# Spreading the preparation of ternary FFN weights over a cross-attention kernel

## What was changed

The FFN work is put at other steps; no operation is added or removed. The sums of magnitudes of units 0 to 3 go from scoring steps 0 to 3 into projection rounds 2 and 3 on ScalarE, and those of units 10 and 11 go from VectorE to ScalarE. VectorE's `thresholds` stand at steps 0, 12 and 24, each the first of eight steps with one half-operation apiece. Loads and TensorE's totals move with them.

```diff
@@ -610,12 +610,14 @@
             split(pe, 2)
             for b in range(B):
                 score(b, b, [knT[v][:, :, b * L:(b + 1) * L] for v in range(2)], L)
+            pe.wait_ge(lo_done, splits_before(3) + 1)
+            totals(0)
             for b in range(B):
                 for j in range(CPB):
                     pe.wait_ge(key_lo, CPB * b + j + 1)
                     score(2 + CPB * b + j, b, kv[j % 2], CH)
-                    if b == 0 and j == 4:
-                        totals(0)
+                    if b and j == CPB - 1:
+                        totals(2)
                 transpose_probs(b, 0, (0,))
                 transpose_probs(b, 0, (1,))
                 weigh(b, 0, (0,))
@@ -625,8 +627,8 @@
                     if u + 1 < PU:
                         transpose_probs(b, u + 1)
                     weigh(b, u)
-                    if u == (7, 2)[b]:
-                        totals(1 + b)
+                    if b == 0 and u == 3:
+                        totals(1)
                     if b and u == 5:
                         acc_transposes(0)
 
@@ -823,10 +825,10 @@
 
         @block.scalar
         def _(act):
-            def magnitudes(j):
+            def magnitudes(j, nth):
                 act.wait_ge(w_loaded[j % 4], 16 * (j // 4 + (2 if j % 4 in (1, 2) else 1)))
-                if j:
-                    act.wait_ge(ffn_abs, j)
+                if nth:
+                    act.wait_ge(ffn_abs, nth)
                 nc.scalar.activation(spare, wst[:, j % 4, :], ACT.Abs, accum_out=asum[:, j:j + 1]).then_inc(ffn_abs, 1)
 
             def weight_high(place, loaded, dst):
@@ -892,9 +894,18 @@
             round_act(act, 1)
             act.wait_ge(full, fulls_before(2))
             weight_high(2, 16, w0)
-            round_act(act, 2)
+            round_act(act, 2, (0, 1))
+            act.wait_ge(inits, 1)
+            magnitudes(3, 0)
+            round_act(act, 2, (2,))
+            magnitudes(0, 1)
+            round_act(act, 2, (3,))
             keys_high(0, 0)
-            round_act(act, 3)
+            round_act(act, 3, (0,))
+            magnitudes(1, 2)
+            round_act(act, 3, (1, 2))
+            magnitudes(2, 3)
+            round_act(act, 3, (3,))
             keys_high(0, 1)
             for b in range(B):
                 for j in range(CPB):
@@ -903,19 +914,14 @@
                         keys_high(b, j + 1)
                     if j == CPB - 1:
                         values_high(b, 0)
-                    if g < 4:
-                        act.wait_ge(inits, 1)
-                        magnitudes(g)
-                    if g == 7:
-                        load_unit(4)
+                    if g in (3, 5, 7):
+                        load_unit((g + 5) // 2)
+                    if g in (16, 18, 20):
+                        load_unit(g // 2 + 1)
                     if g == 18:
-                        load_unit(8)
-                    if g == 20:
-                        load_unit(9)
-                        magnitudes(8)
-                    if g == 22:
-                        load_unit(10)
-                        magnitudes(9)
+                        magnitudes(8, 8)
+                    if g in (20, 21, 22):
+                        magnitudes(g - 11, g - 11)
                 exponent(b, 0, (0,))
                 probs_high(b, 0, (0,))
                 exponent(b, 0, (1,))
@@ -934,10 +940,10 @@
                         values_high(b, 1, (1,))
                     if u + 2 < PU:
                         exponent(b, u + 2)
-                    if g in (9, 10, 11):
-                        load_unit(g - 4)
-                    if g == 24:
-                        load_unit(11)
+                    if g == 9:
+                        load_unit(7)
+                    if g == 15:
+                        load_unit(8)
                     if b and u == 1:
                         act.wait_ge(wo_loaded, 16)
                         nc.scalar.copy(wo[0], wo_raw[:, :, :]).then_inc(wo_hi, 1)
@@ -1185,33 +1191,12 @@
                                                in1=tern[:, :], op0=ALU.is_gt, op1=ALU.subtract, saturate=False).then_inc(ffn_tern, 1)
 
             def weights_step(g):
-                if g == 5:
-                    thresholds(0)
-                    ternary_low(0)
-                elif g == 6:
-                    ternary(0)
-                elif g == 7:
-                    ternary_low(1)
-                elif g in (8, 9, 10):
-                    ternary(g - 7)
-                    if g < 10:
-                        ternary_low(g - 6)
-                elif g in (11, 12, 13, 14):
-                    magnitudes(g - 7)
-                elif 16 <= g < 24:
-                    if g == 16:
-                        thresholds(1)
-                    if g % 2 == 0:
-                        ternary_low(4 + (g - 16) // 2)
-                    else:
-                        ternary(4 + (g - 16) // 2)
-                elif g in (24, 25):
-                    magnitudes(g - 14)
-                elif 27 <= g < 31:
-                    if g == 27:
-                        thresholds(2)
-                    ternary_low(g - 19)
-                    ternary(g - 19)
+                if g in (0, 12, 24):
+                    thresholds(g // 12)
+                if 8 <= g < 12:
+                    magnitudes(g - 4)
+                if g % 12 < 8:
+                    (ternary_low, ternary)[g % 2](g // 12 * 4 + g % 12 // 2)
 
             dve.wait_ge(wq_hi, 1)
             nc.vector.tensor_tensor(w0[1][:, 0:2, :], XSRC[0][:, 0:2, :], raw(w0[0][:, 0:2, :]), ALU.subtract).then_inc(wq_lo_dve, 1)
```

## The computation

```python
def weight_quant(w):
    scale = 1.0 / jnp.clip(jnp.mean(jnp.abs(w)), EPS)
    wq = jnp.clip(jnp.round(w * scale), -1.0, 1.0) / scale
    return w + jax.lax.stop_gradient(wq - w)
...
x = x + xattn(layernorm(x), ctx_2048, wq, wk, wv, wo)   # softmax over 4096 + 256 keys
x = x + attn(layernorm(x), ...)
x = x + ffn(layernorm(x), w_gate, w_up, w_down)         # silu(gate) * up, Hadamard, down
```

## The kernel as it stood

| what | measured |
|---|---|
| time, profiled execution | 458.61 us, span 456.8 us, granted clock 0.97 |
| time, median of 3 | 459.46 us |
| busy: PE, DVE, ACT, POOL | 415.7, 340.9, 219.9, 79.5 us |
| `ternary_low` on DVE (L1179), x12 | 1283 ns each |
| `ternary` on DVE (L1184), x12 | 2348 ns each |
| magnitudes on DVE (L1163), x6 | 2278 ns each |
| low halves of one value block (L1121), two of 128 x 1024 | 2.35 us |
| low halves of one step's probabilities (L1143) | 1.22 us |
| TensorE's weighing step without waits (L563 and L576), 8 transposes and 24 products | 6.6 us |
| totals on TensorE (L584), 3 counts of two instructions | 0.9 us in all |
| high halves of a key or value block on ACT (L852) | 2.00 us |

### Profiler output for the unedited kernel

How to read it: one execution, slowest core, us unless ns; L and a number is a source line. 1 busy time by engine, 2 the same in 40 slices (tenths; PEclk the granted TensorE clock), 3 DMA queues, 4 the chain that set the end, 5 groups by cost and what they waited for, 6 DMA issues and landing times.

```text
span 456.8 us, 5814 instructions
## 1 busy us (share of the span) xinstructions
PE 415.7 (91%) x2288; PEld 326.5 (71%) x2288; DVE 340.9 (75%) x471; ACT 219.9 (48%) x331; POOL 79.5 (17%) x66
## 2 busy tenths in 40 slices
PE   6999999988999999988899999999956787899696
PEld 6888988877788888877788887887644542665573
DVE  5424466969997789968999683227986899999962
ACT  2533365367666335567765612235542352455162
POOL 2640000000000000000600414000000119853900
PEclk8899999999999999999999999999995988999989
DMA  7964045565865557737554300000000000000001
GB/s 263 381 246 169 12 176 197 194 227 209 289 263 184 183 191 283 299 148 291 211 238 139 136 1 0 1 0 1 3 0 1 0 0 1 1 1 25 23 1 47
DMA packets 9243, 57.52 MB, mean 126 GB/s; under 512 B 1024, under 2 KB 1280, under 8 KB 2688
## 3 DMA queue, kind: packets, MB, share of 16 engines
q1 hardware_dynamic: 8064, 48.76, 29.1%
q10 hardware_dynamic: 1152, 8.39, 4.9%
HBM read 56.10 MB, written 1.05 MB: 125 GB/s over the span
## 4 chain that ended last, share of the span: by engine, by line
PE 64%; DVE 25%; ACT 4%; DMA 3%; issue 3%; SPq 1%; POOL 0%; DVEq 0%; ACTq 0%
PE ps L553 20%; PE ps L576 15%; PE ps L327 14%; DVE wst L429 4%; DVE wst L1300 3%; PE ps L599 2%; DVE arena L1121 2%; PE ps L787 2%; DVE wst L428 2%; PE ps L563 2%; DMA wst<-in_xattn_wq 2%; PE ps L768 2%; DVE wt L1184 2%; DVE wst L1364 1%; DMA wst<-in_ffn_down 1%
## 5 line engine op out<-in xcount | busy, mean ns | idle before, releaser
L576 PE MATMUL ps<-arena,pT 128*128 128x512 f32 x408 | 97.8, 394 | 2.5 <-DVE pT L1143 2.5
L852 ACT CAST arena<-stage 128x1024 fp32r<-128x1024 f32 x64 | 64.2, 1049 | 72.5 <-PE ps L553 43.0
L553 PE MATMUL ps<-arena 128*128 128x512 f32 (+1 forms) x432 | 93.4, 378 | 0.0
L553 PEld LDWEIGHTS ps<-arena 128*128 128x128 f32 x432 | 77.8, 188 | 14.9
L576 PEld LDWEIGHTS ps<-arena,pT 128*128 128x128 f32 x408 | 75.2, 188 | 18.2 <-DVE pT L1143 3.3
L327 PE MATMUL ps<-arena 128*128 128x512 f32 x288 | 66.7, 391 | 0.4 <-DVE arena L352 0.4
L327 PEld LDWEIGHTS ps<-arena 128*128 128x128 f32 x288 | 54.1, 189 | 11.8 <-issue 0.7
L352 DVE TENSOR_TENSOR arena<-ps,arena 128x512 fp32r<-128x512 f32 x24 | 16.3, 690 | 46.8 <-ACT arena L346 46.8
L1121 DVE TENSOR_TENSOR arena<-stage,arena 128x1024 fp32r<-128x1024 f32 x32 | 39.7, 1272 | 3.9 <-ACT arena L852 3.9
L1113 DVE TENSOR_TENSOR arena<-stage,arena 128x1024 fp32r<-128x1024 f32 x32 | 37.8, 1221 | 5.0 <-ACT arena L852 5.0
L513 POOL TENSOR_TENSOR arena<-wo_raw,arena 128x512 fp32r<-128x512 f32 x4 | 7.0, 1790 | 185.2 <-ACT arena L943 185.2
(11 more groups left out here) (130 smaller groups left out, 581.0 us busy)
## 6 DMA issues: line engine op xcount, KB each, us to landing
stage<-in_ctxT SPq DMA_DIRECT2D x16, 1024.0 KB, 4.9
stage<-in_ctx SPq DMA_DIRECT2D x16, 1024.0 KB, 4.8
wst<-in_ffn_gate SPq DMA_DIRECT2D x4, 1024.0 KB, 12.4
wst<-in_ffn_up ACTq DMA_DIRECT2D x4, 1024.0 KB, 4.8
wst<-in_ffn_down ACTq DMA_DIRECT2D x4, 1024.0 KB, 5.5
x_sb<-in_x SPq DMA_DIRECT2D x4, 256.0 KB, 3.3
wst<-in_xattn_wq SPq DMA_DIRECT2D x2, 512.0 KB, 7.2
wst<-in_xattn_wk SPq DMA_DIRECT2D x1, 1024.0 KB, 7.2
```

What stands on the lines that cost most here:

```text
L553: last = nc.tensor.matmul(S[s % 2][:, q, 0:n], qT[u][:, c, b * L + q * P:b * L + (q + 1) * P], keys[v][:, c, :], start=(c == 0 and j == 0) ...
L576: last = nc.tensor.matmul(PV[:, q, :], pT[u % 2][m][:, t, q * P:(q + 1) * P], vals, start=(u == 0 and t == 0 and j == 0), stop=(u == CPB a ...
L852: nc.scalar.copy(kv[i % 2][0][:, 2 * s:2 * s + 2, :], KSRC[i % 2][:, 2 * s:2 * s + 2, :]).then_inc(kv_hi, 1)
```

## Timing with the edit

Change in run time: -0.22%.

The kernel after takes 458.42 us (median of 20 runs, 457.49 to 459.74) and the one before 459.49 us (20 runs, 458.10 to 461.16): a ratio of 0.9978, 95% interval 0.9967 to 0.9988. That is 1.1 us faster, between 0.55 and 1.5. The profiled execution of the kernel after, 459.74 us, is the slowest of its 20 and lies above the profiled one of before (458.61 us); so the traces are compared here stage by stage, and not by their ends.

What follows compares the result with a forecast made beforehand. TensorE was taken to set the pace, with only its idle time to be won: 2.5 us of waits for VectorE, less 0.5, plus 0.3, gives 2.3 us and 457.2 us, range 455.9 to 459.1.

Steps and rivals of the forecast that it cites:

- The 1.27 us of batch 1 are the steps with whole ternary pairs: Batch 1, last stretch of 180 to 240 us: TensorE's 1.27 us idle comes from steps with whole pairs and goes.
- The 1.2 us of batch 0 should go too: Batch 0 weighing: the other 1.2 us of TensorE's 2.5 us waits for VectorE's low half of transposed probabilities should go.
- One half-operation a step: Weighing steps: with one half-operation each, VectorE has at most 5.9 us against TensorE's about 6.6 us and keeps up.
- The change leaves the first kind alone: From scoring to weighing: TensorE's five waits for exponentials, 5.1 us in all, stay as they are.
- that move of the third total: TensorE's third total moves under a wait for exponentials, gaining about 0.3 us more.
- The 0.5 us to be given back in batch 0: Batch 0's last scoring steps become like batch 1's, so exponential waits cost 2.8 us, not 2.3: 0.5 us lost.
- Projections and scoring: ScalarE's four magnitudes (1.91 + 0.19 us each) fit 2.13 us gaps in the projections; batch 0's scoring takes batch 1's pattern without idle TensorE.

Runs made afterwards that it cites:

- both comparisons: Kernel after against kernel before, neither edited: 458.42 against 459.49 us (20 runs each), then again 458.61 (12 runs) against 459.75 us (23 runs, ratio 0.9972).

## Review

### Why the prediction was right in its direction and twice too large

**What was forecast, and what came.** A gain of 2.3 us was forecast, to 457.2 us; it was 1.1 us, to 458.42, inside the range of 455.9 to 459.1. The attention stage, where the change acts, became 2.1 us shorter in both traces (211.9 to 209.8 us). So the sum for the stage was nearly right, but by terms that cancelled. Two things that the forecast put at nothing, without a reason, failed: that TensorE would wait for the moved second total (it waited 1.28 us; the stage is 0.8 us shorter with most of that gone), and that start, output product and FFN would stay as they were (they took about 1.0 us more, by the medians of both comparisons). Each is taken up below.

**Main cause of the gain: the load of one weight unit no longer holds up ScalarE, and behind it VectorE, in batch 1.** The FFN's weights come in 12 units. Batch 1 went from 103.6 to 101.1 us. In the kernel before, ScalarE stood for 2.76 us at the issue of unit 11's load, which waited for VectorE to make unit 7 ternary. That delayed exponentials and value conversions, and the late load delayed VectorE; TensorE then waited 0.52 us for exponentials and 1.27 us for the low half of probabilities. The change makes unit 7 ternary and issues the load four steps earlier. With that chain put back (unit 7 ternary late, the load issued behind it, unit 11's magnitudes on VectorE), batch 1 was 103.56 us again; without it, and with whole ternary pairs as before, it stayed at 101.12 us. How the 2.5 us split between ScalarE's stand and VectorE's late work was not measured apart.

**"The 1.27 us of batch 1 are the steps with whole ternary pairs": wrong.** A whole pair is both half-operations of a unit in one step. The number was read from a stretch of 20 us that has the pairs in it, but the wait ended at 224.43 us and the first pair began at 228.37, 3.9 us later. With whole pairs in batch 1 and all else as after, no wait came back. A pair makes 7.0 us of VectorE work against TensorE's 6.3 us a step (7.2 and 6.6 in the forecast), but VectorE was 3.0 us ahead when the pairs began. The term had the right size for the wrong reason.

**"The 1.2 us of batch 0 should go too": for the most part.** Here the reason fits the trace before, though no run puts it to the test alone: with both kinds of half-operation in each step, VectorE's low halves came 7.0 us apart, and TensorE waited for two of them.

```profile
...
113.23 1.22 DVE L1143 TENSOR_TENSOR pT<-ps,pT 128x1024 fp32r<-128x1024 f32 x1
...
120.22 1.22 DVE L1143 TENSOR_TENSOR pT<-ps,pT 128x1024 fp32r<-128x1024 f32 x1
...
```

```profile
...
114.51 5.74 PE L576 MATMUL ps<-arena,pT 128*128 128x512 f32 x24 [0.90 <-DVE pT L1143]
...
121.49 5.74 PE L576 MATMUL ps<-arena,pT 128*128 128x512 f32 x24 [0.37 <-DVE pT L1143]
...
```

After the change 0.45 us is left. "One half-operation a step" does not hold for the first weighing step: the code gives it the work of the last scoring step as well, and VectorE did unit 3's second half-operation (from 107.40 us) and unit 4's magnitudes (from 109.66 us) one after the other.

**"The change leaves the first kind alone", the waits for exponentials: wrong.** 5.1 us became 4.4: one of the five, 0.52 us, belonged to the chain of the held load, and the third total now stands ahead of another, which fell from 1.58 to 1.41 us. The forecast put that move of the third total at 0.3 us; it is worth about 0.15. The 0.5 us to be given back in batch 0 never came: its two waits are 1.59 and 0.71 us after, 1.58 and 0.72 before. The 0.5 us by which batch 1's waits were longer was the wait of 0.52 us from that chain, and not the price of batch 1's scoring steps.

**What the sum left out: a new wait for the second total.** TensorE totals the magnitudes of each weight matrix in two short products. The prediction counted what the moved work costs VectorE and not when TensorE asks for its result. In batch 0 the total stood behind weighing step 3, where TensorE arrived 1.28 us ahead of VectorE's sum for unit 7. That ate the 0.8 us that batch 0 won in waits for VectorE (0.90 and 0.37 us down to 0.45), and batch 0 became 0.4 us longer. With the total one set of transposes later, the wait was 0.45 us, the stage 0.8 us shorter and the kernel at 456.25 us, 2.4 us under the kernel after in that comparison; 0.8 of the 2.4 us is explained.

**Projections and scoring: right.** Four magnitudes of 1.91 us ran in gaps of 2.13 us, with 0.23 us left, and no eviction came late; scoring in batch 0 showed no wait.

**The missing microsecond: open.** 2.1 us were won in the attention stage and 1.1 us in the kernel. Linear attention took 90.7 us in every trace. Taken from the median times less the two stages that repeat, start, output product and FFN together took 155.1 and 155.3 us before and 156.1 and 156.3 after: about 1.0 us more, and with the second total put later 154.7. In the traces, each a single execution, output product and FFN were 107.5 and 107.3 us before and 109.4 and 108.9 after, and most of that difference lies where TensorE's granted clock was lower. Before, then after (a stretch's length; busy us of PE, PEld, DVE, ACT, POOL; clock):

```profile
...
362.00:380.00 18.00, 13.40 (x66) 5.86 (x64) 16.72 (x42) 9.28 (x14) 4.97 (x6) 0.91 0.00 0
...
430.00:458.00 28.00, 18.17 (x127) 13.16 (x126) 13.62 (x23) 10.49 (x12) 3.75 (x3) 0.94 0.05 20
...
```

```profile
...
362.00:380.00 18.00, 14.57 (x64) 6.39 (x64) 15.31 (x37) 8.93 (x14) 4.49 (x4) 0.81 0.00 1
...
430.00:458.00 28.00, 19.41 (x130) 14.29 (x129) 13.98 (x23) 10.40 (x12) 4.10 (x3) 0.88 0.05 20
...
```

The spells at 1.2 GHz reach over products that TensorE runs without a gap: 24 products of gate and up took 5.34 us before and 6.30 after, the last Hadamard transform 3.81 and 4.46 us.

```profile
...
369.90 5.34 PE L747 MATMUL ps<-wt,stage 128*128 128x512 fp8e4 x24
...
437.65 3.81 PE L768 MATMUL ps<-cst,wst 128*128 128x128 f32 x32 [0.32 <-ACT stage L1051]
...
```

```profile
...
369.27 6.30 PE L749 MATMUL ps<-wt,stage 128*128 128x512 fp8e4 x24
...
438.10 4.46 PE L770 MATMUL ps<-cst,wst 128*128 128x128 f32 x32 [0.17 <-ACT stage L1057]
...
```

Neither simple reason, the time at which the FFN is reached or the new schedule as such, fits all traces: with the attention of the kernel after delayed by 3.8 us, output product and FFN took 107.6 us in the one execution traced (2.6 us under its median), and with the held load put back 109.4. With the FFN left out of both kernels the gain was 1.5 us, so part of the loss came without an FFN. The Trainium skill ("TensorE: Matmul & The Clock Gate", Part 1) says that the clock gate keeps its own time and does not restart with a kernel, so that the point where the clock rises varies from run to run. The traces agree in so far as the same output product and FFN code took 107.3 to 110.4 us over eight traces; two traces of one kernel lay 0.2 us apart before and 0.5 us after. If only chance were at work, the kernel would have won all of the 2.1 us on average, and the intervals of the two comparisons (at most 1.5 and 2.1 us) hardly allow it. What costs the microsecond stays open.

### What to carry to other kernels

A DMA issue with a wait, placed on an engine that also computes, stops that engine's work: look in the trace for idle time just ahead of or behind an issue, and put the issue where its condition has long been met. When work moves, ask for each consumer of it, a 0.3 us total included, whether the result will be there when the consumer arrives. Read which wait ends at what time before a mechanism is given to it: a total over a stretch of 20 us fitted a cause that had nothing to do with it.

### What was not expected of the hardware

VectorE's subtraction of 128 x 1024 values with both inputs in SBUF takes 1.22 us, and up to 2.3 us while GpSimd subtracts too. In the kernel after, two of them beside GpSimd took 4.25 us instead of 2.35:

```profile
...
217.91 4.25 DVE L1127 TENSOR_TENSOR arena<-stage,arena 128x1024 fp32r<-128x1024 f32 x2 [0.22 <-ACT arena L854]
...
```

The Trainium skill ("SBUF — State Buffer", Who interferes with whom) says that a VectorE instruction with two SBUF inputs contends with a GpSimd instruction that reads SBUF. The traces agree, and GpSimd pays too: its four operations on `wo` took 7.0 us in the trace before, beside 4.1 us of VectorE's subtractions, and 9.4 us in that after, where about 7 us of VectorE's work with two SBUF inputs ran beside them.

A wait costs TensorE more than the idle time shown. In batch 1 before, the step with 0.52 us of waiting took 7.09 us from its first weighing product to that of the next (209.30 to 216.39), the same step after, without a wait, 6.35 (211.02 to 217.37): 0.74 us for 0.52. The step with 1.27 us of waiting took 1.57 us more than one without, its total left out. So two waits of 1.79 us by the list cost 2.3 of the 2.5 us that batch 1 lost.
